# Relation stage: the order of TensorE's step, and the types' one-hot matrix on VectorE

## The diff under test

The two passes of ScalarE that make `typT` from `p_t` (distance, then one minus it, clipped at zero) become one pass of VectorE (is equal, times one), which VectorE issues behind the placing of messages and ahead of `finish`. TensorE's step is turned round: first the selection of t-1, then the types of t, then the sums of t-3.

```diff
--- before.py
+++ after.py
@@ -1854,7 +1854,6 @@
             s_oh = sem("rl_onehot_ready")
             s_gl = sem("rl_types_gathered")
             s_gf = sem("rl_types_placed")
-            s_tf = sem("rl_type_distances")
             s_tt = sem("rl_types_turned")
             s_tc = sem("rl_types_copied")
             s_w = sem("rl_matrices_selected")
@@ -1940,16 +1939,6 @@
                         place(t.back(-3))
                         if t.back(-1).has():
                             stage(t.back(-1))
-                        if t.has():
-                            n = tiles_of(t)[2]
-                            hold(act, s_tt, t.n + 1)
-                            if t.from_(2):
-                                hold(act, s_w, t.n - 1)
-                            act.activation(typT[:, t.par, 0:n * P], p_t[0:R, t.par, 0:n * P], ACT.Abs, scale=-1.0,
-                                           bias=part[0:R, 0:1]).then_inc(s_tf, 1)
-                            hold(act, s_tf, t.n + 1)
-                            act.activation(typT[:, t.par, 0:n * P], typT[:, t.par, 0:n * P], ACT.Relu, scale=-1.0,
-                                           bias=ones[0:R, 0:1]).then_inc(s_tc, 1)
                         if t.back(1).has():
                             onehot(t.back(1))
                     for b in range(3):
@@ -1995,6 +1984,14 @@
                             sc[:, b.slot, 0:n, MASK:MASK + COLS].rearrange("p g (c a) -> p g c a", a=1)
                             .broadcast_to([P, n, COLS, 2 * C]), ALU.mult).then_inc(s_m, 1)
 
+                    def types(b):
+                        n = tiles_of(b)[2]
+                        dve.wait_ge(s_tt, b.n + 1)
+                        if b.from_(2):
+                            dve.wait_ge(s_w, b.n - 1)
+                        dve.tensor_scalar(typT[:, b.par, 0:n * P], p_t[0:R, b.par, 0:n * P], part[0:R, 0:1],
+                                          ones[0:R, 0:1], ALU.is_equal, ALU.mult).then_inc(s_tc, 1)
+
                     def pair_of(b):
                         k = b.slot // 2
                         return acc[0:BP, k, 0:PAIR].rearrange("p (n k f) -> p n k f", k=2, f=C), b.round * UNROLL + 2 * k
@@ -2030,6 +2027,8 @@
                             join_sums(o)
                         if b.has():
                             place(b)
+                        if t.has():
+                            types(t)
                         if ends:
                             finish(o)
                     run_steps(dve, step, drain=3)
@@ -2053,15 +2052,6 @@
                         mm.then_inc(s_mm, 1)
 
                     def step(t):
-                        if t.back(3).has():
-                            sums(t.back(3))
-                        if t.has():
-                            n = tiles_of(t)[2]
-                            if t.from_(2):
-                                hold(pe, s_tc, t.n - 1)
-                            lo, hi, n = tiles_of(t)
-                            pe.matmul(p_t[0:R, t.par, 0:n * P], pick[:, bass.ds(t.round, 1)].broadcast_to([GROUPS, R]),
-                                      types_h[:, lo * P:hi * P], start=True, stop=True).then_inc(s_tt, 1)
                         b = t.back(1)
                         if b.has():
                             n = tiles_of(b)[2]
@@ -2072,6 +2062,15 @@
                                 mm = pe.matmul(p_w[:, b.par, g * C * C:(g + 1) * C * C],
                                                typT[:, b.par, g * P:(g + 1) * P], Wr[:, :], start=True, stop=True)
                             mm.then_inc(s_w, 1)
+                        if t.has():
+                            n = tiles_of(t)[2]
+                            if t.from_(2):
+                                hold(pe, s_tc, t.n - 1)
+                            lo, hi, n = tiles_of(t)
+                            pe.matmul(p_t[0:R, t.par, 0:n * P], pick[:, bass.ds(t.round, 1)].broadcast_to([GROUPS, R]),
+                                      types_h[:, lo * P:hi * P], start=True, stop=True).then_inc(s_tt, 1)
+                        if t.back(3).has():
+                            sums(t.back(3))
                     pe.wait_ge(s_gf, 2)
                     run_steps(pe, step, drain=3)
 
```

## The computation

```python
W_rel = jnp.matmul(w_comp, V).reshape(num_rels, in_dim, out_dim)      # 90 types, 16 x 16 each
h_src = h[src]
e = jnp.concatenate([h_src @ Ws.T, he @ Ws.T, h[dst] @ Ws.T], axis=1) @ Wa.T
msg = jnp.einsum('ei,eio->eo', h_src, W_rel[rel_type]) * e
x = x + jax.ops.segment_sum(msg, dst, num_segments=n_nodes)
```

## The kernel as it stood

| | |
|---|---|
| median of three runs | 3278.03 us (3276.02 to 3280.02) |
| profiled execution | 3275.6 us, span 3273.8 us |
| TensorE busy, whole span | 2616.6 us, 80% |
| VectorE busy | 1985.3 us, 61% |
| ScalarE busy | 1423.2 us, 43% |
| GpSimd busy | 2222.9 us, 68% |

### Its profile

The page is one execution under the profiler, slowest core; times in us unless marked ns, Lnnn a source line. Parts: engine busy times, 40 slices in busy tenths (PEclk is TensorE's granted clock), DMA queues, the critical chain, the costliest instruction groups (busy, mean ns, idle before and its releaser), DMA issues. The chain is left out here.

```text
span 3273.8 us, 74997 instructions
## 1 busy us (share of the span) xinstructions
PE 2616.6 (80%) x17637; PEld 2409.5 (74%) x17637; DVE 1985.3 (61%) x4543; ACT 1423.2 (43%) x4289; POOL 2222.9 (68%) x2347
## 2 busy tenths in 40 slices
PE   1438888888799999997999999666665558888888
PEld 0438888888699999997999998665555546666666
DVE  8956555555576566654444444455555547777777
ACT  2104444444222222222222222355555538888887
POOL 1017777777577777766777777677777747777775
PEclk9999999999899999998999999755555559999999
DMA  6123333333587777875555555211111111111111
GB/s 110 26 62 79 93 93 89 93 93 93 161 235 220 222 226 224 223 207 144 148 148 151 149 150 145 74 20 19 19 19 19 19 18 17 18 18 17 18 19 17
DMA packets 281699, 320.67 MB, mean 98 GB/s; under 512 B 161994, under 2 KB 184365, under 8 KB 281581
## 3 DMA queue, kind: packets, MB, share of 16 engines
q1 hardware_dynamic: 180951, 191.04, 21.3%
q0 software_dynamic: 75120, 76.93, 12.9%
q10 hardware_dynamic: 25574, 52.09, 4.2%
HBM read 190.71 MB, written 129.92 MB: 98 GB/s over the span
## 5 line engine op out<-in xcount | busy, mean ns | idle before, releaser
L1001 POOL DMA_INDIRECT l_rows<-t,l_idx x960 | 914.0, 952 | 335.1 <-issue 268.2
L1472 DVE TENSOR_SCALAR l_oh<-l_nodes_by_column,l_scalars 127x365 f32<-127x365 f32 (+2 forms) x960 | 506.9, 583 | 546.4 <-PE l_p_sum L1524 539.3
L1524 PE MATMUL l_p_sum<-l_oh,l_rows 128*128 128x219 f32 (+5 forms) x3840 | 683.4, 327 | 46.6 <-DMA l_rows<-t,l_idx 29.4
L1524 PEld LDWEIGHTS l_p_sum<-l_oh,l_rows 128*128 128x128 f32 x3840 | 617.4, 192 | 104.4 <-issue 67.5
L1562 ACT ACTIVATE l_hiddenT<-l_p_sum 128x375 f32<-128x375 f32 (+1 forms) x640 | 241.5, 429 | 806.4 <-PE l_p_sum L1524 796.4
L1001 POOL DMA_INDIRECT l_rows<-y_narrow,l_idx x480 | 457.9, 954 | 146.3 <-issue 131.7
L1885 POOL DMA_INDIRECT rl_rows<-h_and_dot,rl_idx x440 | 415.2, 944 | 161.3 <-issue 110.1
L1754 PE MATMUL l_acc<-l_rowx,l_oh 128*125 128x80 f32 x1520 | 329.5, 417 | 239.8 <-DVE l_rowx L1678 213.3
L1634 POOL DMA_INDIRECT l_rows<-y_narrow,l_idx x440 | 417.2, 948 | 148.5 <-issue 133.8
L1754 PEld LDWEIGHTS l_acc<-l_rowx,l_oh 128*125 128x125 f32 x1520 | 322.2, 331 | 247.0 <-issue 247.0
L1534 PE MATMUL l_p_z<-W,l_hiddenT 128*125 128x128 f32 (+1 forms) x3200 | 393.7, 264 | 0.2
(11 more groups left out here) (225 smaller groups left out, 3701.4 us busy)
## 6 DMA issues: line engine op xcount, KB each, us to landing
l_own<-t SPq DMA_DIRECT2D x320, 280.0 KB
t<-l_post SPq DMA_DIRECT2D x160, 280.0 KB
t<-l_post ACTq DMA_DIRECT2D x160, 280.0 KB
l_rows<-t,l_idx POOLq DMA_INDIRECT x960
l_rows<-y_narrow,l_idx POOLq DMA_INDIRECT x920, 2.3
l_own<-t SPq DMA_DIRECT2D x320, 32.5 KB
rl_rows<-h_and_dot,rl_idx POOLq DMA_INDIRECT x440, 2.3
h_and_dot<-l_h SPq DMA_DIRECT2D x40, 166.0 KB
```

Of the source, the lines that this page charges most:

```text
L1001: pool.indirect_dma_start(out=rows[:, b.slot, g, :], out_offset=None, in_=tab, in_offset=bass.IndirectOffsetOnAxis(ap=idx[:, b.slot, g:g + ...
L1472: ins = dve.tensor_scalar(hot(b.par, g, 0, LIVE), nodes_cp[0:LIVE, :, lo // COLS:hi // COLS], sc[0:LIVE, b.slot, D0 + g:D0 + g + 1], sc[0: ...
L1524: mm = pe.matmul(sum_bank(b.par, k, lo // COLS, hi // COLS), rows[:, b.slot, g, :], hot(b.par, g)[:, first:last, :], start=False, stop=g = ...
```

## On the chip

The kernel now needs 7.4% more time.

The changed kernel takes 3518.88 us (median of four runs, 3516.29 to 3527.80) against 3277.53 us before (3276.02 to 3280.02). The ratio is 1.074, 95% interval 1.072 to 1.0761: slower by 241 us. Forecast were 3390 us, between 3345 and 3460. The direction was right, the size was less than half of what came, and the time lies outside the range.

What follows compares the result with a forecast made beforehand. The prediction took waits between TensorE and VectorE as the bound: 12.6 + 4.2 + 0.2 = 17.0 us a round instead of 14.1, times 40 is 116 us, put at 112. Forecast 3390 us, between 3345 and 3460.

Steps and rivals of the forecast that it cites:

- the types' pass: VectorE making the types' one-hot matrix behind the placed messages: about 0.5 us for 384 types out of PSUM.
- the ring: TensorE's last sums, VectorE's take-over, messages and types, then TensorE's selection: TensorE idle 2.1 us, twice a round.
- the long upper side of the range: More idle time on TensorE may also lower its clock; the range goes up to 3460 us.
- the dips: Dips of the clock that lengthened rounds before: a little taken off 116 us, leaving 112 us.
- ScalarE off the path: ScalarE loses two passes a step, but the chain of waits doesn't run over it; no size given.
- The way to the other side: VectorE joins sums ahead of TensorE's need; GpSimd's pace, 13.7 us a round, closes the loop: about 3265 us; faster 0.04.

## Review

### Why the prediction was right in its direction and wrong in its size

**The main cause.** TensorE's new order puts the sums last in its step. VectorE's next placing of messages stands behind the take-over of those sums, and TensorE's next selection stands behind the placed messages and behind the types that VectorE now makes. So twice in each of the 40 rounds TensorE stands still for 2.25 us, and these pauses take its clock from 2.4 to 1.2 GHz for some microseconds of the work that follows. With unused products in the pauses, and nothing else altered, the granted clock of the stage went from 0.80 to 1.00 and the time from 3518.88 to 3394.04 us. With the take-over moved behind the messages and the types, the time was 3318.8 us. The loss of 241 us is 60 us for the order with the clock held up, 56 us for the types' pass inside the ring, and 125 us for the clock.

**The step that failed: the sum had no term for the clock.** In the forecast every pass of the sums and the selection stood at its length at full clock. It said only that more idle time may lower the clock, called that the long upper side of the range, and ended this side at 3460 us. The clock cost 125 us, as much as the ring itself: the sums behind each pause took 2.6 to 3.5 us instead of 1.6 to 1.9.

The trace of before had the price. There a pause of 1.33 us stands in every round, and behind 7 of the 29 pauses of this kind between 2780 and 3200 us the ten passes of sums took 2.6 to 2.9 us instead of 1.59:

```profile
2997.33 1.59 PE L2049 MATMUL rl_acc<-rl_msgx,rl_oh 128*125 128x160 f32 x10 [1.33 <-DVE X L2018]
...
3011.41 2.90 PE L2049 MATMUL rl_acc<-rl_msgx,rl_oh 128*125 128x160 f32 x10 [1.33 <-DVE X L2018]
...
3027.08 1.59 PE L2049 MATMUL rl_acc<-rl_msgx,rl_oh 128*125 128x160 f32 x10 [1.34 <-DVE X L2018]
```

The round with the dip took 15.67 us, from 3011.41 to 3027.08, and the one in front of it 14.08 us: 1.6 us for one dip. An estimate from these rows, one dip behind each of two pauses in 40 rounds, is 127 us; 125 were measured. What the rows of before couldn't tell is how often a pause of 2.25 us brings a dip, as after 1.33 us only one in four did. The forecast took these dips only as a little to be subtracted.

**The ring and its price at full clock: the mechanism right, its number in part by luck.** The forecast had the two pauses add 2.9 us a round, 112 us in all. The kernel whose pauses were filled took 115 us more than before. Its round is 17.33 us where the forecast had 17.0, so the ring was put 0.3 us too low; but the rounds of before, dips included, took 14.42 us on average from 2781.33 to 3185.16 us and not 14.09, so the dips, for which 4 us were taken off, were worth about 13 us. The two misses nearly cancel.

**The types' pass: too small.** It was put at 0.5 us, by halving 0.887 us as the length of a pass over 768 elements. That number is the mean of passes of two widths; those over 768 elements took 0.95 or 0.96 us. The types' pass took 0.67 us for 384 elements and 0.53 us for 256, so by these two about 0.25 us of it would be there whatever the width, and halving a long pass loses half of that. VectorE also began its take-over 0.16 us behind the last sums, not 0.1. The pause came out as 2.25 instead of 2.1 us, 12 us in all. The Trainium skill ("VectorE: DVE Perf Modes", section "The TRN2 errata — SBUF-src ops pay a fixed extra latency per instruction") gives 120 cycles and, where no faster mode applies, one for each element of an operand in PSUM. An estimate from that page is 0.53 us for 384 elements; the trace has 0.67 us and decides.

**ScalarE off the path: right.** With the types on VectorE and TensorE's order of before the kernel took 3286.41 us, 8 us more: two passes a step less on ScalarE and one more on VectorE together brought no gain and cost little.

**The way to the other side: did not come.** It supposed that VectorE takes over the sums ahead of TensorE's need, so that GpSimd's gathers set the pace. VectorE waited 3.2 to 3.5 us for the sums instead, and GpSimd waited for the messages.

**What one expectation missed later.** With TensorE's order alone 3430 to 3500 us were expected and 3410.96 came. Its pause is 1.57 us instead of 2.25, and the clock fell once a round instead of twice: 0.87 instead of 0.80, 73 us instead of 125. So the clock's price can't be carried over from one kernel to the next as a fixed addend. Order and types together cost 241 us and the two alone 132 and 8 us; of the 101 us between, 52 are the clock's larger share, and about 48 are the types' pass, which costs 56 us inside the ring and 8 us outside it.

### What to carry to other kernels

When the order of work on one engine is turned round, follow each buffer and each sum once round the loop between the engines: work that stood in a wait (here about 1.8 us of types and selection) no longer fills it if it comes ahead of what the other engine waits for. When TensorE sets the time and a change leaves it pauses of this size in every turn (1.57 and 2.25 us here), give the clock a term of its own. Look in the trace of before for a place where a pause has already doubled a pass, take from there what one dip costs a round, and let the range run from no dip to one behind every pause. To learn how much of a loss is the clock, fill the pause with products that nobody reads, few enough that the wait ends where it did: if the granted clock goes up and the kernel gets faster, that part was the clock.

### What the runs showed of the hardware that was not expected

- Pauses of 2.25 us between stretches of full-clock work are enough to lower the clock, and it mostly falls after the work has begun again: behind the pause at 3116.5 us the selection still ran in 1.55 us, and the sums after it took 3.27 us at a granted 0.57. It was so behind 34 of the 41 pauses from 2780 to 3200 us.
- The fall doesn't follow every pause. In the kernel with the order alone a pause of 1.57 us at 3102.8 us was followed by 6.1 us at full clock, and the next, of 1.56 us, by sums of 3.03 us. In the kernel before, 7 of 29 pauses of 1.33 us were followed by slow sums. Why one pause of the same length is followed by a fall and another isn't, no run here shows. Idle times of 0.72 us, and of up to 1.2 us with the take-over last, went with a granted clock of 1.00 over 420 us.
- Fourteen passes of unused products, 1.69 us in each pause, made the kernel 125 us faster.
